# The last head's output product: half of its tokens sorted by expert, half dense

## What was changed

In the last head, tokens 0 to 511 are now treated as in the other heads: their rows are scattered, loaded as a list of 15 tiles (`half_sorted`), multiplied by 45 matmuls, stored to a DRAM tensor of their own, gathered and added. Tokens 512 to 1023 stay dense (96 matmuls). TensorE's order behind step 7 is: the first two groups of list transposes, dense tile 4, the other transposes, the 15 list tiles, dense tiles 5 to 7. GpSimd scatters the half list, gathers head 6's products and then the half's. In step 1 the tile and expert lists and output gates are computed between the query and key products and no more amid the values; the next-but-one head's query and key weights are loaded behind a step's output weights instead of at the next step's begin. In the front, GpSimd's subtractions for the low weight parts are cut into four pieces each. The diff, cut to its core (the drains, the splits of the half list and the ordering within step 7 are left out):

```diff
...
+def dense_entry(t):
+
+    return 0 if t == TH else HT + t - TH
+
+
+def half_free(j):
+    return LAST_FREE + 1 + j // 4
+
+
+def dense_free(t):
+    return LAST_FREE if t == TH else LAST_FREE + HT // 4 + t - TH
...
@@ -477,17 +503,15 @@
 
             sp.wait_ge(vw_lo, 6)
             sp.dma_start(r_stage[:, :], o_w[0]).then_inc(ld_exp, 16)
+            sp.dma_start(stage_qk, qk_t[2]).then_inc(ld_qk, 16)
 
             def load_gates(t):
 
-                if t == 0:
+                if t == TH:
                     sp.wait_ge(gates_in, 1)
                     sp.dma_start(gate_dram, gates_turned).then_inc(gate_stored, 16)
-                if t < 4:
-                    sp.wait_ge(gate_stored, 16)
-                    sp.wait_ge(score_ready, FH)
-                else:
-                    sp.wait_ge(prod_ready, t - 3)
+                sp.wait_ge(gate_stored, 16)
+                sp.wait_ge(score_ready, FH)
                 sp.dma_start(gate_b[t % 4], gate_dram[t * E:(t + 1) * E, :].partition_broadcast(P))\
                     .then_inc(ld_gates[t % 4], 16)
 
...
                              put[n % PUTS][:, 0:tiles_put * D].rearrange("p (a n) -> p a n", a=tiles_put))\
                     .then_inc(rows_put[n % PUTS], 16)
 
+            def load_half():
+
+                sp.wait_ge(rows_scattered, LAST * 256 + 128)
+                sp.wait_ge(rows_added, (FH - 3) * NT + 2)
+                sp.dma_start(half_sorted, rows_dram[0:HT * P, :].rearrange("(j p) d -> p j d", p=P))\
+                    .then_inc(rows_loaded, 16)
+
+            def put_half(n):
+
+                tiles_put = min(2, HT - 2 * n)
+                for j in range(2 * n, 2 * n + tiles_put):
+                    if by_vector(j):
+                        sp.wait_ge(acc_free, half_free(j) + 1)
+                    else:
+                        sp.wait_ge(out_taken, taken_at(LAST, j) + 1)
+                sp.dma_start(outs_last[2 * n * P:(2 * n + tiles_put) * P, :].rearrange("(a p) n -> p a n", a=tiles_put),
+                             put[n % PUTS][:, 0:tiles_put * D].rearrange("p (a n) -> p a n", a=tiles_put))\
+                    .then_inc(rows_put[n % PUTS], 16)
+
             def step(h, last=False):
 
                 load_sorted(h - 1)
                 sp.wait_ge(ow_lo, h * 2)
                 if not last:
                     sp.dma_start(r_stage[:, :], v_w[h + 1]).then_inc(ld_exp, 16)
-                    sp.dma_start(stage_qk, qk_t[h + 1]).then_inc(ld_qk, 16)
                 else:
                     sp.dma_start(r_stage[:, :], o_w[h]).then_inc(ld_exp, 16)
                 if last:
-                    for t in range(4):
+                    for t in range(TH, NT):
                         load_gates(t)
                 for n in range(ST // 2):
                     put_rows(h - 1, n)
+                    if last and n == HALF_LOADED:
+                        load_half()
                 if last:
-                    for t in range(4, NT):
-                        load_gates(t)
+                    for n in range((HT + 1) // 2):
+                        put_half(n)
                 if not last:
                     sp.wait_ge(vw_lo, h * 3 + 6)
                     sp.dma_start(r_stage[:, :], o_w[h]).then_inc(ld_exp, 16)
+                    if h + 2 < FH:
+                        sp.dma_start(stage_qk, qk_t[h + 2]).then_inc(ld_qk, 16)
 
             for h in range(1, FH - 1):
                 step(h)
             step(FH - 1, last=True)
             out_v = out.rearrange("(t p) d -> t p d", p=P)
-            for t in range(NT):
-                sp.wait_ge(acc_free, LAST_FREE + t + 1)
-                sp.wait_ge(rows_added, (FH - 2) * NT + t + 1)
+            for t in STORED:
+                if t < TH:
+                    sp.wait_ge(rows_added, LAST * NT + t + 1)
+                else:
+                    sp.wait_ge(acc_free, dense_free(t) + 1)
+                    sp.wait_ge(rows_added, (FH - 2) * NT + t + 1)
                 sp.dma_start(out_v[t], xres[:, t, :]).then_inc(out_stored, 16)
             sp.wait_ge(out_stored, 16 * NT)
 
@@ -606,7 +655,9 @@
                     pool.wait_ge(w_scaled, rank("sc", "vs")["sc", i] + 1)
                 else:
                     pool.wait_ge(w_hi[name], 1)
-                pool.tensor_tensor(hl[1], src, hl[0], ALU.subtract).then_inc(w_lo[name], 1)
+                for k in range(KD):
+                    last = pool.tensor_tensor(hl[1][:, k], src[:, k], hl[0][:, k], ALU.subtract)
+                last.then_inc(w_lo[name], 1)
 
             def value_weights_low(part):
 
@@ -615,8 +666,10 @@
                 c = part - 1
                 pool.wait_ge(w_scaled, rank("sc", "vs")["vs", part] + 1)
                 pool.wait_ge(vw_lo, part)
-                pool.tensor_tensor(v_hl[1][:, c].rearrange("p k n -> p (k n)"), stage_v[:, c],
-                                   v_hl[0][:, c].rearrange("p k n -> p (k n)"), ALU.subtract).then_inc(vw_lo, 1)
+                staged = stage_v[:, c].rearrange("p (k n) -> p k n", k=KD)
+                for k in range(KD):
+                    last = pool.tensor_tensor(v_hl[1][:, c, k], staged[:, k], v_hl[0][:, c, k], ALU.subtract)
+                last.then_inc(vw_lo, 1)
 
             def bias(k, f, t):
 
@@ -724,10 +777,34 @@
                         pool.indirect_dma_start(rows_dram, bass.IndirectOffsetOnAxis(ap=pos_now[:, n:n + 1], axis=0),
                                                 ctx_rows[:, t, :], None).then_inc(rows_scattered, 16)
 
+            def scatter_half():
+
+                pool.wait_ge(rows_loaded, LAST * 16)
+                pool.wait_ge(ctx_free, ctx_at(LAST, 0) + 1)
+                for t in range(TH):
+                    for s in range(2):
+                        n = t * 2 + s
+                        pool.indirect_dma_start(rows_dram, bass.IndirectOffsetOnAxis(ap=pos[:, LAST, n:n + 1], axis=0),
+                                                ctx_rows[:, t, :], None).then_inc(rows_scattered, 16)
+
+            def gather_half(t):
+
+                if t == 0:
+                    for k in range(PUTS):
+                        pool.wait_ge(rows_put[k], LAST * 48 + 32)
+                pool.wait_ge(rows_added, (FH - 2) * NT + t + 1)
+                for s in range(2):
+                    n = t * 2 + s
+                    pool.indirect_dma_start(back[:, t, s, :], None, outs_last,
+                                            bass.IndirectOffsetOnAxis(ap=pos[:, LAST, n:n + 1], axis=0))\
+                        .then_inc(rows_back[t], 16)
+
             def gather(h, t):
 
+                rows = pos[:, h] if is_head(h, FH - 2) else pos_back
...
@@ -769,8 +846,12 @@
 
             for h in range(2, FH):
                 step(h, last=h == FH - 1)
+            scatter_half()
+            pool.wait_ge(rows_turned, LAST * SG + HG)
             for t in range(NT):
                 gather(FH - 2, t)
+            for t in range(TH):
+                gather_half(t)
 
 
         @block.scalar
...
@@ -1451,6 +1549,10 @@
                     place_back(h - 2)
                 for m in range(4):
                     take_qk(h, m)
+                    if first and m == 0:
+                        tile_experts()
+                    if first and m == 1:
+                        output_gates()
                 for n in range(2 * NT):
                     if n % TH == 0 and n < NT:
                         dve.wait_ge(ctx_ready, ctx_at(h - 1, n // TH) + 1)
@@ -1465,9 +1567,6 @@
                         turn_head(h)
                     if n == 7 and not last:
                         place_rows(h)
-                    if n == 8 and first:
-                        tile_experts()
-                        output_gates()
                     if 8 <= n < 8 + SG:
                         sorted_low(h - 1, n - 8)
                     if not first and n in (8, 11, 14, 15):
...
+            def take_dense(t, added):
+
+                dve.wait_ge(acc_ready, acc_at("out", LAST, dense_entry(t)) + 1)
+                if added:
                     dve.wait_ge(rows_added, (FH - 2) * NT + t + 1)
-                dve.scalar_tensor_tensor(out=xres[:, t, :], in0=accb(acc_bank("qk", t))[:, :],
+                dve.scalar_tensor_tensor(out=xres[:, t, :], in0=accb(acc_bank("qk", dense_entry(t)))[:, :],
                                          scalar=1.0 / (WSCALE * ASCALE), in1=xres[:, t, :],
                                          op0=ALU.mult, op1=ALU.add).then_inc(acc_free, 1)
-                if t + 4 < NT:
-                    gated_low(t + 4)
-                for n in LATE_ADDS[t]:
-                    if n <= t:
-                        dve.wait_ge(acc_free, LAST_FREE + n + 1)
-                    add_rows(FH - 2, n)
+
+            def end():
+
+                half_low(0)
+                half_low(1)
+                gated_low(NT - 1)
+                for t in range(TH, NT):
+                    add_rows(FH - 3, t)
+                half_low(2)
```

(156 more changed lines are left out.)

29 lines of the change are left out of this document (19 added, 10 removed).

## What the kernel has to compute

```python
gate_v = _get_sel_gate(x, sel_v_w, rs)      # top 2 of 8 experts in each head, zeros elsewhere
gate_o = _get_sel_gate(x, sel_o_w, rs)
q = jnp.einsum('bsd,hpd->bhsp', x, q_w.reshape(H, P, D))
k = jnp.einsum('bsd,hpd->bhsp', x, k_w.reshape(H, P, D))
xv = jnp.einsum('bsd,hedp->bshep', x, v_w.reshape(H, E, D, P))
v = jnp.einsum('bshep,bshe->bhsp', xv, gate_v)
att = jax.nn.softmax(jnp.einsum('bhqp,bhkp->bhqk', q, k) * SCALE, axis=-1)
ctx = jnp.einsum('bhqk,bhkp->bqhp', att, v)
weighted = ctx[:, :, :, None, :] * gate_o[..., None]
out = jnp.einsum('bshep,hepd->bsd', weighted, o_w.reshape(H, E, P, D))
```

## Where the time went without the edit

| what | before |
| --- | --- |
| time, median of three runs | 855.3 us |
| the profiled execution's own time | 855.29 us |
| its span in the trace | 853.5 us |
| TensorE (PE) busy | 799.4 us, 94% |
| VectorE (DVE) busy | 611.4 us, 72% |
| GpSimd (POOL) busy | 358.0 us, 42% |
| ScalarE (ACT) busy | 280.9 us, 33% |
| mean DMA rate over the span | 173 GB/s |
| store of one output tile (256 KB), issue to landing | 3.6 us |

### Profiler output for the unedited kernel

One profiled execution on the slowest core, in us unless ns is written; L12 is line 12 of the kernel. 1 busy time (PEld: TensorE's weight loads), 2 busy tenths in 40 slices (PEclk: granted clock), 3 DMA queues, 4 the chain that ended last, 5 costly groups with the idle time before them and its releaser, 6 DMA issues.

```text
span 853.5 us, 17102 instructions
## 1 busy us (share of the span) xinstructions
PE 799.4 (94%) x6549; PEld 396.8 (46%) x6550; DVE 611.4 (72%) x1194; ACT 280.9 (33%) x384; POOL 358.0 (42%) x374
## 2 busy tenths in 40 slices
PE   6899959868998997999999999999999999999898
PEld 2455444433554443544544544454454445445443
DVE  5633764677896677538786886877788687688896
ACT  5644632522402212421351243124135223231710
POOL 3623461342005440563283367327428534750053
PEclk9999979968999999999999999999999999999999
DMA  9330124000000342497188549819836962984675
GB/s 338 137 143 7 39 75 137 1 2 0 2 1 1 119 130 95 142 354 281 53 310 284 222 163 354 293 41 345 298 146 244 347 229 105 360 279 155 244 240 194
DMA packets 56216, 147.45 MB, mean 173 GB/s; under 512 B 7680, under 2 KB 10816, under 8 KB 54112
## 3 DMA queue, kind: packets, MB, share of 16 engines
q1 hardware_dynamic: 43040, 108.91, 35.3%
q0 software_dynamic: 12544, 36.71, 12.9%
q10 hardware_dynamic: 576, 1.05, 0.3%
HBM read 93.40 MB, written 53.25 MB: 172 GB/s over the span
## 4 chain that ended last, share of the span: by engine, by line
PE 75%; DVE 13%; issue 5%; DMA 3%; POOL 2%; ACT 2%; SPq 0%; DVEq 0%; ACTq 0%; POOLq 0%
PE bank L1565 50%; PE bank L1877 10%; PE bank L1891 5%; DVE r_w L1394 2%; PE bank L1858 2%; PE bank L1842 2%; PE bank L1607 1%; DMA outs_dram<-r_mid 1%; DMA r_v<-qk_t 1%; PE bank L1653 1%; PE bank L1671 1%; DVE xt_split L1089 1%; PE bank L1827 1%; PE bank L1637 1%; POOL rstd L631 1%
## 5 line engine op out<-in xcount | busy, mean ns | idle before, releaser
L1565 PE MATMUL bank<-r_split,xt_split 128*128 128x512 f16 x1536 | 344.1, 380 | 0.0
L1565 PEld LDWEIGHTS bank<-r_split,xt_split 128*128 128x128 f16 x1536 | 149.9, 98 | 168.5 <-issue 1.4
L724 POOL DMA_INDIRECT rows_dram<-r_w,r_pt x112 | 140.6, 1255 | 146.3 <-ACT r_w L944 80.9
L1394 DVE SCALAR_TENSOR_TENSOR r_w<-bank,gate_h,r_w 128x128 f32<-128x128 f32 x448 | 156.8, 350 | 50.4 <-PE bank L1565 36.4
L737 POOL DMA_INDIRECT r_qk<-outs_dram,r_pt x112 | 113.2, 1010 | 94.1 <-DVE r_pt L1438 46.9
L1877 PE MATMUL bank<-r_w,r_mid 128*128 x483 | 107.1, 379 | 2.7 <-ACT r_mid L958 1.7
L1565 PE MATMUL bank<-xt_split,r_v 128*128 128x512 f16 x384 | 84.6, 379 | 3.1 <-ACT r_mid L958 2.3
L1877 PEld LDWEIGHTS bank<-r_w,r_mid 128*128 128x128 f16 x483 | 47.1, 98 | 58.8 <-issue 7.1
L1565 PE MATMUL bank<-r_w,xt_split 128*128 128x512 f16 (+1 forms) x288 | 57.5, 360 | 3.1 <-issue 3.1
L1565 PEld LDWEIGHTS bank<-xt_split,r_v 128*128 128x128 f16 x384 | 37.0, 98 | 49.4 <-ACT r_mid L958 4.7
L925 ACT ACTIVATE r_w<-r_stage 128x2048 f16<-128x2048 f32 x14 | 26.0, 1902 | 81.2 <-DMA r_stage<-o_w 81.2
(11 more groups left out here) (211 smaller groups left out, 961.5 us busy)
## 6 DMA issues: line engine op xcount, KB each, us to landing
outs_dram<-r_w SPq DMA_DIRECT2D x42, 512.0 KB, 4.2
outs_dram<-r_mid SPq DMA_DIRECT2D x35, 512.0 KB, 3.9
r_stage<-v_w SPq DMA_DIRECT2D x8, 2048.0 KB, 7.7
r_stage<-o_w SPq DMA_DIRECT2D x8, 2048.0 KB, 11.2
r_v<-qk_t SPq DMA_DIRECT2D x8, 512.0 KB, 9.5
r_v<-gate_dram SPq DMA_DIRECT2D x8, 512.0 KB, 7.1
xres<-x SPq DMA_DIRECT2D x2, 1024.0 KB, 12.1
out<-xres SPq DMA_DIRECT2D x8, 256.0 KB, 3.6
```

Of the source, the lines that this page charges most:

```text
L724: pool.indirect_dma_start(rows_dram, bass.IndirectOffsetOnAxis(ap=pos_now[:, n:n + 1], axis=0), ctx_rows[:, t, :], None).then_inc(rows_sca ...
L1394: ins = dve.scalar_tensor_tensor(out=v, in0=part, scalar=scale, in1=v, op0=ALU.mult, op1=ALU.add)
L1565: last = pe.matmul(bank[:, 0:width], stat(a, k), mov(b, k), start=(k == 0 and (a, b) == (0, 0)), stop=(k == KD - 1 and a == 1))
```

## On the chip

New time over old: 1.0117, so slower.

The kernel became slower: 867.1 us (median of five runs, 863.7 to 868.2) against 855.3 us; the ratio is 1.0117, with a 95% interval of 1.0089 to 1.0145. The forecast was 849.

What follows compares the result with a forecast made beforehand. TensorE, busy 94% of the span, was taken to bound the kernel through the heads. Sum: 855.3 - 4.5 (step 1) - 2.5 (front) - 1 (step 7) + 2 (tail) = 849.3; predicted 849 us, range 841 to 857.

Steps and rivals of the forecast that it cites:

- GpSimd's queue and the DMA engines replace TensorE: Tail: TensorE done near 842, but 24 gathers end at 848 to 851, the kernel near 855 against 853.5; loss of 2 us.
- The strongest way to slower: Tail: gathers beside the new stores take 2 us each, GpSimd ends 12 us later: 860 us; slower overall given 0.14.
- Step 1: Expert lists moved beneath query and key products, load of head 2's weights earlier, against TensorE's 5.43 us idle: 4.5 us back.
- The front: A four-column VectorE operation takes 4.02 us, held by GpSimd's subtraction; cut in four, held about 1 us: 2.5 us back.
- Less work in step 7: Step 7, before the tail: less work there gives back about 1 us.

## Afterwards

### Why the prediction was wrong

The main cause: half of the last head's output was moved from a run of matmuls, which needs nothing behind it but one addition and a store, to a way through DRAM that ends with 19 to 20 us of gathers, landing, additions and stores, with little left for TensorE to do beside them. In the changed kernel this end begins 41.9 us after step 7's last product, while all of the old tail (from that product to the kernel's end) took 44.6 us. With only the dense tail put back the kernel took 845.8 us, against 867.1 with the sorted half and 855.3 before.

Of the 16.9 us by which the tail grew, 9.9 went when the sixteen gathers of the sibling head (head 6, whose products are gathered in the same tail) were left out of it, a further 2.3 when the half list was also loaded earlier (5.0 when that was done alone), and 4.6 stayed with both gone. Of the 9.9, 8.2 lie between the list's last product and the half's first gather, 14.5 us long with the sibling's gathers and 6.3 without. In that stretch the last product's copy waits for an earlier store to free its buffer, and then its own store has to land; beside the gathers the two took 8.48 and 8.65 us.

Point by point:

- *"GpSimd's queue and the DMA engines replace TensorE; of the gain of 10 us nothing stays, I count a loss of 2."* The direction was right; this term of the sum was mis-sized, 2 us for what measured 16.9, and that alone made the forecast wrong. The step that failed: the sum let GpSimd's 24 gathers run without a gap from about 815 on, and gave no time to the waits ahead of them. Gathers of the sibling head were to start at about 815, that is 6 us into the tail as it then lay, and started 15.2 us into it, because TensorE first idled 5.57 us for the list's load, and the last transposes, for which the gathers wait, come behind a dense tile of 24 matmuls (6.87 us). The eight gathers of the half were to follow without a gap; they waited 5.95 us for the last store of the products to land. Landing, additions and store were to take 6 us and took 9.0 (856.3 to 865.3). Only the gathers themselves were quicker than assumed, 1.3 us each and not 1.35 to 1.5. These four are 9, 6, 3 and about -3 us: the 15 that were missing.
- What the sum left out was the order of the links. It said that the half must be stored, but the store of its products has no term of its own in the sum. In the page of the kernel before such a store lands in about 4 us; beside the gathers it took 8.5, and two such stores stand one behind the other on the path.
- *The strongest way to slower: gathers of 2 us each, 860 us.* The size of the danger was seen, its mechanism was not: the gathers kept their pace (1.3 us each), and beside them the stores took longer instead.
- *Step 1: 4.5 us back, by moving the expert lists away and loading weights earlier.* It gave 6.0 us in the changed kernel, and with these moves alone the kernel took 846.8 us against 853.6 before in the same series. The mechanism was right: the group of transposes that TensorE reached after 5.43 us of idle time, behind VectorE's lists, now starts without any, and ScalarE has its weights 15 us sooner; 1.20 us of idle time appear two groups earlier, for the sorted list's own load (rows below). The two moves were not tried apart. Two sizes were off: the 3.7 us are the lists alone, with the gates it is 6.3 (324.69 to 331.03); and behind the idle time the granted clock was 0.50 for 3 us (the 1.2 GHz level), a cost that went with it.
- *The front: 2.5 us back from cutting GpSimd's subtractions.* Wrong. The waiting was read rightly, as the rows below show, but there is not one small operation behind the long one, there are four that depend on each other, and each now meets a piece: 4.6 us became 4.4. With step 1's moves alone the kernel took 846.8 us, and with the cut as well 845.8, a difference within the runs' spread, which by itself would leave room for 2.5 us.
- *Less work in step 7: 1 us back.* It gave nothing: from the first product of that step to the last, 76.3 us before and after.

Step 1 in the changed kernel, the first and the third group of those transposes in its timeline; the third is the one that had waited 5.43 us:

```profile
322.70 0.66 PE L1990 MATMUL bank<-ident,r_mid 128*128 128x128 f32 x4 [1.20 <-DMA r_mid<-rows_dram]
...
328.81 0.60 PE L1990 MATMUL bank<-ident,r_mid 128*128 128x128 f32 x4
```

The front in the kernel with step 1's moves alone; the timeline of GpSimd's whole subtraction and the four small VectorE operations behind it (start us, us, engine, line, operation):

```profile
113.67 4.06 POOL L620 TENSOR_TENSOR r_split<-r_stage,r_split 128x2048 f16<-128x2048 f32 x1
113.73 4.01 DVE L1081 TENSOR_TENSOR nw<-rstd 128x4 f32<-128x4 f32 x1 [1.13 <-POOL rstd L633]
117.78 0.16 DVE L1082 TENSOR_TENSOR nw<-nw,var 128x4 f32<-128x4 f32 x1
117.98 0.17 DVE L1083 TENSOR_SCALAR nw<-nw 128x4 f32<-128x4 f32 x1
118.18 0.16 DVE L1084 TENSOR_TENSOR rstd<-rstd,nw 128x4 f32<-128x4 f32 x1
```

The changed kernel, the same with the subtraction in four pieces:

```profile
116.71 4.48 POOL L671 TENSOR_TENSOR r_split<-r_stage,r_split 128x512 f16<-128x512 f32 x4
116.77 1.11 DVE L1177 TENSOR_TENSOR nw<-rstd 128x4 f32<-128x4 f32 x1 [1.13 <-POOL rstd L684]
117.92 1.08 DVE L1178 TENSOR_TENSOR nw<-nw,var 128x4 f32<-128x4 f32 x1
119.03 1.08 DVE L1179 TENSOR_SCALAR nw<-nw 128x4 f32<-128x4 f32 x1
120.14 1.07 DVE L1180 TENSOR_TENSOR rstd<-rstd,nw 128x4 f32<-128x4 f32 x1
```

From the first small operation's start to the last one's end it is 4.6 us with the whole subtraction and 4.4 with its pieces. The Trainium skill, page "SBUF — State Buffer", section "SBUF: two separate sides", says of SBUF (the memory on the chip that the engines work from) that a GpSimd operation and a VectorE operation that has two inputs in SBUF, while GpSimd's reads SBUF, or runs in a two-port mode, exclude each other, and that the later one waits for the whole instruction of the first. Both traces agree with that, 4.01 us once or four times about 1.1; the third of the four is a TENSOR_SCALAR, with one tensor as input, and no run shows its mode.

What stays open: how the 4.6 us that are left with both waits gone split between the wait of 3.9 us for dense tile 4's bank (VectorE is busy with older additions) and the fixed end; that order was not changed in a run. Nor is it settled whether the four store buffers cost anything: with buffers of their own for the last stores the kernel took 862.2 us, with an interval that overlaps the change's, and a tail of 61.1 us in the trace of its slowest execution, where waits for VectorE had taken the place of those for buffers.

### What to carry to other kernels

Count the work that the last engine does after the final matmul, not the matmuls: here eight gathers, their landing, the additions and the last store needed 19 to 20 us from the first gather on, in all five kernels with a sorted half, and a saving of about 10 us of matmuls could not pay for them. In the other heads a whole step (some 73 us) lies behind the sorted product to hide that path; the last head has none. And price a transfer by a row in which the same neighbours run: a store that landed in 3.6 us without the sixteen gathers took 8.5 beside them.

### What the runs showed of the hardware

- The stores' landing doubled beside the gathers: 8.5 us against 3.6 for 512 KB, 8.6 against 4.2 for 256 KB, at a DMA share of 0.96 and 375 GB/s. With buffers that let the stores go out sooner they took longer (9.6 and 10.3 us), and the last one landed at nearly the same point of the tail, 40.5 us against 41.0. The Trainium skill, page "DMA: Bandwidth & Descriptors", section "Queues, rings and completion order", says that each DMA engine takes turns between its queues, a packet at a time; the landing times agree with that, and no run here shows the turns themselves.
- After TensorE's idle time of 5.57 us the granted clock was 0.50 (the 1.2 GHz level) from 809.4 to 814 us, and 1.00 (2.4 GHz) from 815 on; the eight transposes took 1.94 us and dense tile 4's 24 matmuls 6.87. With the list loaded early, where TensorE idled 0.65 and 0.75 us, the clock stayed at 1.00 and they took 1.06 and 5.35; behind its later wait of 3.94 us it was 0.50 until 818.3. So the 5.57 us cost about 2.4 us more than themselves.
- The front ends at different times in executions of the same code: the run of 60 matmuls after the expert ranks began between 261.1 and 265.2 us in the six traces with the cut subtractions, at 262.2 and 263.7 in the two without. The kernel before ranged from 851.9 to 857.7 us in twenty runs. A difference of 2 us between single runs says nothing in this kernel; that is why the tails were compared by stretches.
